# A fused attention and mixture-of-experts layer: one product for the v row, a reordered gate projection, GpSimd weight splits, and plain gathers for 12 blocks

### What does this kernel compute?

```python
# x: [16, 512, 128], 8 heads of 16
xn = layernorm(x); q, k, v, g = xn @ Wq.T, xn @ Wk.T, xn @ Wv.T, xn @ Wg.T
q, k = rope(q), rope(k)
kv, ksum, vsum = sum_s k v^T, sum_s k, sum_s v                 # per head
num = (q @ kv) * scale + vsum;  den = (q . ksum) * scale + 512
x = x + ((num / den + conv5(v)) * g) @ Wo.T
y = layernorm(x); p = softmax(y @ gate_w.T); top 2 experts e with weights p[e]
x = x + sum_e p[e] * (silu(y @ w1[e] + b1[e]) @ w2[e] + b2[e])  # 128 -> 512 -> 128
```

### What does the change do?

The v row (the sum of v, added to every numerator, with 512 for the denominators) had its high and low parts in two one-partition tiles, each multiplied by a row of ones; now they stand in partitions 0 and 32 of one 33-partition tile, the others being zero or multiplied by zero, and one product adds both. The gate projection stands ahead of the transposes of the next block's tokens in TensorE's order. GpSimd, and not VectorE, subtracts the weights' high halves from the weights, and ScalarE makes one of the high halves a step earlier. Plain blocks are 12 of 16, not 4, with a ring of six buffers, two of which reuse tiles of the attention stage. ScalarE also casts one of four hidden chunks in tiles 7 to 38. In VectorE's routing chain the token's low parts come later and four statistics earlier, and the early tile table is made one step later.

```diff
-LAST_PLAIN = 4
+LAST_PLAIN = 12
+N_FIRST = 6
-EARLY_AT = EARLY_FROM + 3
+EARLY_AT = EARLY_FROM + 4
...
-        ones_r = sa("ones_r", [1, P], F32R)
-        vrow_h = sa("vrow_h", [1, ND], F32R)
-        vrow_l = sa("vrow_l", [1, ND], F32R)
+        ends = sa("ends", [VR, P])
+        ends_r = sa("ends_r", [VR, P], F32R)
+        vrow = sa("vrow", [VR, ND], F32R)
...
-        first_got = [sb(f"first_got{i}", [P, SUB, D]) for i in range(LAST_PLAIN)]
+        first_got = [sb(f"first_got{i}", [P, SUB, D])[:] for i in range(N_FIRST - 2)]
+        first_got += [r[:].rearrange("p (j d) -> p j d", j=SUB) for r in (oT, yT)]
...
-            return CASTS_FROM * FC <= n < CASTS_TO * FC and n % 2 == 0
+            return n % FC == 0 and n >= CASTS_TO * FC or CASTS_FROM * FC <= n < CASTS_TO * FC and n % 2 == 0
...
-                    nc.tensor.matmul(kvp[0:1, 0:D], xsum[o][:], wproj[:, 4, :], start=True, stop=True).then_inc(s["vs_psum"], 1)
+                    nc.tensor.matmul(kvp[0:VR, 0:D], xsum[o][:].to_broadcast([P, VR]), wproj[:, 4, :], start=True, stop=True).then_inc(s["vs_psum"], 1)
...
-                        nc.tensor.matmul(both, ones_r[:], vrow_h[:].unsqueeze(1).to_broadcast([1, 2, ND]), start=True, stop=False)
-                        nc.tensor.matmul(both, ones_r[:], vrow_l[:].unsqueeze(1).to_broadcast([1, 2, ND]), start=False, stop=True)
+                        nc.tensor.matmul(both, ends_r[:], vrow[:].unsqueeze(1).to_broadcast([VR, 2, ND]), start=True, stop=True)
...
+                if on(i, 0):
+                    if on(i, 2):
+                        after(pe, "x2_ready", i - 1)
+                    project(GW[:], 2, par, "g_psum")
                 if on(i, -1):
                     after(pe, "xn_ready", i + 2)
                     after(pe, "xnTl_ready", i + 1)
                     if on(i, 3):
                         after(pe, "lgs_ready", i - 2)
                     transposes(XB, lambda j: xn[:, j, :], "xnT_psum")
-                if on(i, 0):
-                    if on(i, 2):
-                        after(pe, "x2_ready", i - 1)
-                    project(GW[:], 2, par, "g_psum")
...
-                    nc.scalar.copy(vrow_h[0:1, 0:D], kvp[0:1, 0:D]).then_inc(s["v_row"], 1)
+                    nc.scalar.copy(vrow[:, 0:D], kvp[0:VR, 0:D]).then_inc(s["v_row"], 1)
...
+                if 0 <= i < E // 2:
+                    split_high(2 * i + 1)
                 if on(i, 0):
                     after(act, "g_psum", b + 1)
                     after(act, "o_ready", b - 1)
                     nc.scalar.copy(gT[par][:], GW[:]).then_inc(s["g_saved"], 1)
-                if 0 <= i < E // 2:
-                    split_high(2 * i)
-                    split_high(2 * i + 1)
+                if 0 <= i + 1 < E // 2:
+                    split_high(2 * i + 2)
...
+            def split_low(e):
+                after(pool, "w_high", e + 1)
+                nc.gpsimd.tensor_tensor(wres[:, e, WPACK:2 * WPACK], wraw[e % 2][:], wres[:, e, 0:WPACK].bitcast(F32),
+                                        ALU.subtract).then_inc(s["w_low"], 1)
...
+                if 0 <= i < E // 2:
+                    split_low(2 * i)
                 if on(i, 4):
                     to_experts(f, 0, range(SUB - 1 if on(i, 0) else SUB))
...
                 if has_ln(i):
                     spreads(i, par)
+                if 0 <= i < E // 2:
+                    split_low(2 * i + 1)
...
-                after(pool, "combined", b - N_GOT + 1, alone=True)
+                after(pool, "combined", b - N_FIRST + 1 if plain(b) and plain(b - N_FIRST) else b - N_GOT + 1, alone=True)
...
                     if plain(b):
                         nc.gpsimd.indirect_dma_start(
-                            first_got[b - NB + LAST_PLAIN][:, j, :], None, rows_out,
+                            first_got[b % N_FIRST][:, j, :], None, rows_out,
...
                 link(nc.vector.tensor_reduce(red[:, w], lgs[:, w], AX_X, ALU.max), 5)
-                low_tokens(i, 1 - par)
+                if i < NB:
+                    for k in range(6, 10):
+                        statistic(i, par, k)
                 after(dve, "ex_ready", b)
...
+                link(nc.vector.reciprocal(red[:, w], red[:, w]), 11)
+                low_tokens(i, 1 - par)
+                link(nc.vector.tensor_tensor(pr[:, w], ex[:, w], bc(red, n), ALU.mult), 12)
...
-                    nc.vector.tensor_tensor(vrow_l[0:1, 0:D], kvp[0:1, 0:D], vrow_h[0:1, 0:D].bitcast(F32),
+                    low = slice(VR - 1, VR)
+                    nc.vector.tensor_tensor(vrow[low, 0:D], kvp[low, 0:D], vrow[low, 0:D].bitcast(F32),
                                             ALU.subtract).then_inc(s["v_low"], 1)
...
-                if 0 <= i < E // 2:
-                    split_low(2 * i)
-                    split_low(2 * i + 1)
```

More of the change, by code:

```diff
@@ L52 @@
 N_YROW = 5
+VR = 33
 MORE_GOT = 4
@@ L228, in build @@
         xsum = [sa(f"xsum{i}", [P, 1]) for i in range(2)]
-        v_end = sa("v_end", [1, H])
-        ones_r = sa("ones_r", [1, P], F32R)
-        vrow_h = sa("vrow_h", [1, ND], F32R)
-        vrow_l = sa("vrow_l", [1, ND], F32R)
+        v_end = sa("v_end", [VR, H])
+        ends = sa("ends", [VR, P])
+        ends_r = sa("ends_r", [VR, P], F32R)
+        vrow = sa("vrow", [VR, ND], F32R)
         kvbd = sa("kvbd", [P, ND])
@@ L267, in build @@
         names = """first_in wproj_in late_in second_in tabk_in table_in wraw_in0 wraw_in1 bres_in x_in0 x_in1 x_in2 x_in3 x_in4 x_in5
-            consts_set ones_set wsplit w_high w_low bef_set
+            consts_set ends_clear ones_set wsplit w_high w_low bef_set
             st1_ready st2_ready mv1_ready mv2_ready ve_ready ln_rs nb_ready xn_ready xnT_psum xnTh_ready xnTl_ready
@@ L872, in _ @@
             nc.gpsimd.memset(vtok[:, :, D:D + 1], 1.0)
-            nc.gpsimd.memset(v_end[:], float(S)).then_inc(s["ones_set"], 1)
+            nc.gpsimd.memset(ends[:], 0.0)
+            nc.gpsimd.memset(v_end[:], 0.0).then_inc(s["ends_clear"], 1)
+            pool.wait_ge(s["ends_clear"], 1)
+            nc.gpsimd.memset(ends[0:1, :], 1.0).then_inc(s["ends_clear"], 1)
+            nc.gpsimd.memset(ends[VR - 1:VR, :], 1.0).then_inc(s["ends_clear"], 1)
+            nc.gpsimd.memset(v_end[0:1, :], float(S)).then_inc(s["ones_set"], 1)
+            pool.wait_ge(s["ends_clear"], 3)
+            pool.wait_ge(s["ones_set"], 1)
             nc.gpsimd.memset(tail[:], 0.0).then_inc(s["tail_set"], 1)
@@ L961, in _ @@
             dve.wait_ge(s["ones_set"], 1)
-            nc.vector.tensor_copy(ones_r[:], ones_row[:])
-            nc.vector.tensor_copy(vrow_h[:, D:ND], v_end[:])
-            nc.vector.tensor_scalar(vrow_l[:, D:ND], v_end[:], 0.0, None, ALU.mult).then_inc(s["v_ends"], 1)
+            nc.vector.tensor_copy(ends_r[:], ends[:])
+            nc.vector.tensor_copy(vrow[:, D:ND], v_end[:]).then_inc(s["v_ends"], 1)
             def statistic(i, par, n):
@@ L1041, in normalise @@
                 after(dve, "ex_ready", b + n)
-                link(nc.vector.tensor_reduce(red[:, w], ex[:, w], AX_X, ALU.add), 8)
-                link(nc.vector.reciprocal(red[:, w], red[:, w]), 9)
-                link(nc.vector.tensor_tensor(pr[:, w], ex[:, w], bc(red, n), ALU.mult), 10)
+                link(nc.vector.tensor_reduce(red[:, w], ex[:, w], AX_X, ALU.add), 10)
+                link(nc.vector.reciprocal(red[:, w], red[:, w]), 11)
+                low_tokens(i, 1 - par)
+                link(nc.vector.tensor_tensor(pr[:, w], ex[:, w], bc(red, n), ALU.mult), 12)
             def best(link, src, hot, at, n):
@@ L1081, in choose @@
                 shift_logits(b, i, par)
-                if i < NB:
-                    statistic(i, par, 6)
-                    statistic(i, par, 7)
                 link = chain(b * RT_STEPS + 1, i, par)
                 normalise(b, link, i, par, 1)
[L1087 to L1092, removed]
+                best(link, pr[:, 0:SUB], oh[:, 0, 0:SUB], 13, 1)
+                lowest(link, oh[:, 0, 0:SUB], 15, 1)
+                others(link, 18, 1)
+                best(link, pr2[:, 0:SUB], oh[:, 1, 0:SUB], 19, 1)
+                lowest(link, oh[:, 1, 0:SUB], 21, 1)
+                keep(b, link, i, par, 24, 1)
             def place(b, n=1):
@@ L1121, in residual @@
                                         ALU.add).then_inc(s["x2_ready"], 1)
[L1123 to L1126, removed]
             def split_projections():
@@ L1415, in add @@
                     after(dve, "first_added", n + 1)
-                    nc.vector.tensor_tensor(batch(xres, b), batch(xres, b), first_got[n][:], ALU.add
+                    nc.vector.tensor_tensor(batch(xres, b), batch(xres, b), first_got[b % N_FIRST], ALU.add
                                             ).then_inc(s["combined"], 1)
```

### What did one profiled run look like?

How to read it: one execution, slowest core, us unless ns; L and a number is a source line. 1 busy time by engine, 2 the same in 40 slices (tenths; PEclk the granted TensorE clock), 3 DMA queues, 4 the chain that set the end, 5 groups by cost and what they waited for, 6 DMA issues and landing times. The chain is left out here.

```text
span 597.9 us, 10402 instructions
## 1 busy us (share of the span) xinstructions
PE 516.1 (86%) x2853; PEld 409.2 (68%) x2853; DVE 438.9 (73%) x1398; ACT 303.5 (51%) x671; POOL 362.3 (61%) x318
## 2 busy tenths in 40 slices
PE   2999899999989999967894899999999999991491
PEld 2778678777777777756673678777778777770380
DVE  6687787888878887865773688768788879770484
ACT  2445333333333444234874577667677767650362
POOL 3333376777777777876017103888788888877131
PEclk9999898999999999967898899999999999996596
DMA  8526977868888611164266577888799999982343
GB/s 283 164 71 209 354 262 254 302 214 301 301 302 292 220 39 38 39 238 148 92 231 245 220 276 259 281 277 264 254 277 283 293 322 306 305 289 87 122 144 120
DMA packets 65321, 134.21 MB, mean 224 GB/s; under 512 B 8176, under 2 KB 24944, under 8 KB 60272
## 3 DMA queue, kind: packets, MB, share of 16 engines
q1 hardware_dynamic: 51696, 116.23, 54.7%
q0 software_dynamic: 13568, 17.32, 12.2%
HBM read 29.83 MB, written 62.54 MB: 154 GB/s over the span
## 5 line engine op out<-in xcount | busy, mean ns | idle before, releaser
L884 POOL DMA_INDIRECT rows_in<-yrow,slots x128 | 126.0, 985 | 61.8 <-issue 34.5
L1435 DVE TENSOR_TENSOR hl<-hf,hh 128x512 fp32r<-128x512 f32 x156 | 108.5, 696 | 11.9 <-ACT hh L854 6.4
L1433 DVE CAST hh<-hf 128x512 fp32r<-128x512 f32 x144 | 64.3, 447 | 51.2 <-ACT hf L850 40.4
L850 ACT ACTIVATE hf<-qp,wst 128x512 f32<-128x512 f32 x104 | 72.3, 695 | 51.3 <-PE qp L491 31.6
L942 POOL DMA_INDIRECT xres<-rows_out,slots x48 | 78.9, 1644 | 14.6 <-issue 14.6
L933 POOL DMA_INDIRECT yrow<-rows_out,slots x40 | 41.7, 1043 | 47.6 <-DMA rows_out<-yo 35.7
L750 ACT ACTIVATE yrow<-xres,nb,rs 128x128 f32<-128x128 f32 x64 | 26.4, 483 | 58.1 <-DVE nb L1114 38.9
L850 ACT ACTIVATE hf<-kvp,wst 128x512 f32<-128x512 f32 x52 | 36.2, 695 | 32.3 <-PE kvp L491 15.1
L489 PE MATMUL qp<-xT_h,wst 128*128 128x512 f32 x104 | 47.0, 452 | 1.8 <-DVE xT_l L1393 1.8
L484 PE MATMUL gate_wo<-first_sb,yTs 128*128 128x128 f32 x156 | 25.3, 287 | 26.3 <-ACT yTs L862 18.6
L892 POOL TENSOR_TENSOR rs<-ve,half 128x8 f32<-128x8 f32 x20 | 33.8, 1691 | 22.3 <-DVE ve L997 20.8
(11 more groups left out here) (224 smaller groups left out, 1454.8 us busy)
## 6 DMA issues: line engine op xcount, KB each, us to landing
wst<-wres SPq DMA_DIRECT2D x39, 1030.5 KB
rows_out<-tail SPq DMA_DIRECT2D x28, 1280.0 KB
xg<-rows_in SPq DMA_DIRECT2D x39, 272.0 KB
rows_out<-yo SPq DMA_DIRECT2D x39, 256.0 KB
wraw<-in_w_experts SPq DMA_DIRECT2D x8, 512.0 KB, 4.4
out_x<-xres SPq DMA_DIRECT2D x16, 256.0 KB
rows_in<-tail SPq DMA_DIRECT2D x9, 272.0 KB, 4.3
rows_in<-yrow,slots POOLq DMA_INDIRECT x128
```

Source lines behind the costliest of these rows:

```text
L850: nc.scalar.activation(hf[n % N_H][:], hbank(t, c), ACT.Silu, bias=b_part(wst[t % NBUF], c, 1)).then_inc(s["h_silu"], 1)
L884: nc.gpsimd.indirect_dma_start(rows_in, bass.IndirectOffsetOnAxis(ap=slots[:, f, k, j:j + 1], axis=0), rows_of(f)[:, j, :], None).then_inc ...
L1433: nc.vector.tensor_copy(hh[n % N_H][:], hf[n % N_H][:]).then_inc(s["h_high"], 1)
L1435: nc.vector.tensor_tensor(hl[n % N_H][:], hf[n % N_H][:], hh[n % N_H][:].bitcast(F32), ALU.subtract).then_inc(s["h_low"], 1)
```

### What were the times without the change?

| | us |
|---|---|
| median of three runs | 602.38 |
| lowest, highest run | 592.1, 605.26 |
| the profiled execution, its own time | 599.68 |
| span of the profiled execution | 597.9 |
| TensorE busy in the span | 516.1 (86%) |
| VectorE busy | 438.9 (73%) |
| GpSimd busy | 362.3 (61%) |
| ScalarE busy | 303.5 (51%) |

### What did the forecast say?

The prediction took TensorE to set the pace in the attention stage, with DMA engines at 92% from 400 to 500 us. Gains of 7 + 3 + 2 + 6 = 18 us from 602 gave 584 us, range 571 to 597.

### Did it help?

Run time went up by 4.8%.

| | us |
|---|---|
| before, median of 10 runs (lowest to highest) | 596.15 (590.43 to 605.26) |
| after, median of 10 runs (lowest to highest) | 628.53 (617.25 to 634.18) |
| ratio after to before | 1.0478, 95% interval 1.0407 to 1.0549 |
| span of the profiled execution, before and after | 597.9 and 621.5 |

The kernel became 4.8% slower. The ratio leaves disturbed runs out on both sides, so it is not the quotient of the two medians.

The account below looks back on a forecast made before the run.

Parts of the forecast that it names:

- late stop: Before the product at 560.92 us: 15.31 us, blamed on an outstanding row load; less DMA work was to gain 6 us.
- The v row: Attention stage: removing its second product, 0.28 us each, 32 in all, 9.0 us busy, was to gain 7 us.
- The gate projection: Attention stage: put ahead of the transposes, it was to fill waits of 3.2 and 1.4 us, gaining 3 us.
- The weights' low halves: From 30 to 90 us: moving them off VectorE was to touch 4 us of TensorE idling, gaining 2 us.
- these three terms: The forecast gains from the v row, 7 us, the gate projection, 3 us, and the weights' low halves, 2 us.
- The way to the other side: VectorE's chain eats the v row's gain, late stop stays, VectorE waiting for gathers stalls expert products: 604 us.

### Why was the prediction wrong?

The main cause of the slowdown: with 12 plain blocks GpSimd issues its gathers back to back, 1.25 us apart, for tens of microseconds, and while it does so TensorE's signals reach ScalarE late, in the longest waits by 10 us (15 us in the kernel before with the 12 plain blocks alone), so the chain product, activation, next product stands. The changed kernel's ratio to the kernel before was 1.048; with 4 plain blocks again and all else as changed it was 1.003 (0.997 to 1.010); with 12 plain blocks and a GpSimd addition of 0.44 us behind each gather it was 0.990 (0.983 to 0.996). One kernel put the loss on the number of plain blocks, the other on what stands between their gathers: ScalarE's waits for TensorE in the late expert stage fell from 82.6 us to 22.8 with the additions.

- The step that failed: the prediction read the one late stop of the kernel before, 15.31 us, as a row load that waited among the gathers at a 92% DMA load, and counted 6 us as a gain from less DMA work. From 543 to 556 us no packet but the gathers' own was moving, and the DMA engines were 17.7% busy; the transposes that ScalarE then stood 14.68 us for had ended before that row load was issued. The stop came while a row of plain gathers held up TensorE's signals, in the only 4 plain blocks that the kernel had. The change made 12 of them, and the traces lost 46 us between the 77th and the 137th of the 156 activations where 6 us were to be gained.
- What plain gathers bring by themselves is not shown apart. With an addition of 0.44 us behind each, the stretch from the 77th to the 156th activation took 133.4 us, against 159.9 before and 192.3 in the changed kernel; but the late stop of the kernel before, which that run does not have, is part of the difference, and the stretch ahead of it took 155.8 us against 148.8 before. VectorE had room for its additions. Most of the 26 us does not reach the end, because the kernel then ends 31.7 us after the last activation began, where it was 14.7 us before.
- The v row was to give 7 us. The product did go away (5.0 us of busy time from 100 to 240 us), but TensorE's wait before the product that is left, for VectorE's multiplication of q by the sine, rose from 3.2 to 7.7 us in the same stretch. The product was TensorE's work, but TensorE had to wait at that very place for VectorE.
- The gate projection was to give 3 us with the waits that it fills: the 1.4 us before the token transposes are gone, the other 3.2 us grew. The weights' low halves were to give 2 us: TensorE was busy 56.54 of 60 us from 30 to 90 us, 55.96 before, so 0.6.
- The sum of these three terms, 12 us, showed as a lead of 5.9 us at the first activation in the pair of traces, and not reliably: five more traces with the same attention code began the expert stage at 272.2 to 277.4 us, two with the old code at 274.5 and 275.5. With 4 plain blocks the whole kernel took 604.45 us beside 602.38.
- The way to the other side that the prediction named, VectorE standing in order for gathers, to 604 us, was the wrong engine and a small part of the size. VectorE did stand, but behind ScalarE: in the first long stop its wait of 10.05 us ended, at 442.10 us, with ScalarE's cast.
- Why GpSimd's issue holds up TensorE's signals is open. Halving the bytes per gather changed nothing for the better (647.23 us in the one run), two additions behind each four gathers, with the four nearly as close as before, were enough to end the long waits (none above 2.5 us), and the signals between ScalarE and VectorE went through at once during a stop; what path TensorE's signals share with it was not tried.

### What carries over to other kernels?

A stop whose waiting engine names "remote" or an engine that had long finished is worth a look at what all the other engines do at that moment, before it is put down to a transfer: ask the trace whether the suspected transfer was still moving. Before a change makes more of something, find every place where the kernel already does that thing, and look at what stands beside it there. Indirect transfers that GpSimd issues in a long row may need a little other work between them: here 0.44 us behind each turned a 4.8% loss into a 1.0% gain, and longer pauses, which also let the signals through, left GpSimd itself behind (1.016 and 1.101 of the time before).

### What did the runs show of the hardware?

- While GpSimd issued plain gathers 1.25 us apart, ScalarE stood up to 9.87 us for TensorE's signals (14.9 us in the kernel before with the 12 plain blocks alone); with an addition behind each, about 1.65 us apart, the longest such wait was 3.4 us, and with two additions behind each four, the four mostly 1.25 to 1.4 us apart, 2.5 us. In the kernel before, four accumulating gathers of 1.64 us each stand between each four plain ones until the plain blocks begin, and from 385 to 530 us no wait of ScalarE for TensorE was longer than 2.6 us.
- It is not the gathers alone: in the kernel before, while GpSimd issued scatters 1.27 us apart, a product that ended at 320.25 us let ScalarE go at 333.40, and TensorE stood 7.64 us.
- The bar of a product in the trace does not tell when its signal was seen: the one that ends at 428.78 us let ScalarE go at 440.73. The Trainium skill, in "Perfetto Trace Analysis", section "Tensor Engine Instruction (MATMUL, LD_WEIGHTS)", says that the end of a TensorE instruction in a profile is computed and that the signal goes out only after PSUM has acknowledged the write; this trace agrees that the two can differ, here by 12 us. Whether the write or the signal behind it was held up, it does not show.
- The Trainium skill, in "TensorE: Matmul & The Clock Gate", section "The cost: per-tile semaphore tail", gives 26.3 ns as what each signal adds to the tail of a product made of several tiles. That is another cost than the one here: no run shows it, and a delay of 12 us cannot be read from it.
- A stop costs more than itself: from 400 to 500 us TensorE's granted clock was 0.88 in the changed kernel and 1.00 before. Behind the 8.74 us that TensorE stood until 442.94 us it was at its lower level, 1.2 GHz (0.50 from 442.9 to 446.0 us, where it had been 0.97 from 431.0 to 434.5), and the first product took 0.77 us, where one at 432.10 us, ahead of the stop, had taken 0.50.
